# The hypergraph layer's 512-wide activations kept turned, their LayerNorm statistics from a ones column and turned sums of squares

### Which function is being tuned?

```python
# x: (128, 128, 256), adj: (128, 128, 128); four layers, each followed by
x = _layernorm(x + layer(x, adj, ...))
# the second layer, whose inside the change acts on:
def _L1_gnn_ref(x, adj, W1, b1, gamma, beta, W2, b2):
    def hypergraph_conv(x, adj, W, b):
        H = (adj != 0).astype(x.dtype)
        w = adj.reshape(N, -1)[:, :C]
        xw = jnp.einsum('ncd,hd->nch', x, W)
        Dn = jnp.einsum('nce,ne->nc', H, w)
        Dn = jnp.where(Dn > 0, 1.0 / Dn, 0.0)
        Be = H.sum(axis=1)
        Be = jnp.where(Be > 0, 1.0 / Be, 0.0)
        m = Be[:, :, None] * jnp.einsum('nce,nch->neh', H, xw)
        out = Dn[:, :, None] * jnp.einsum('nce,neh->nch', H, m)
        return out + b
    h = jax.nn.relu(hypergraph_conv(x, adj, W1, b1))     # 512 wide
    h = layer_norm(h, gamma, beta)
    y = hypergraph_conv(h, adj, W2, b2)                  # 256 wide
    return y + x
```

### Which lines change?

The two graphs of a pair go through `widen` together, with W1 as the fixed operand, so that the 512 features come out on the partitions (four chunks of 128) and the 2 x 128 nodes along the row. The transposes `turn_h` are gone. The inverse degree can no longer be a factor per partition: it is written to DRAM, read back spread over all partitions, and multiplied into K's columns on GpSimd (`kscale`) ahead of `kx`; `r1` loses its factor. ScalarE adds the bias and takes ReLU from PSUM, makes the high half, and later squares the tile in place; VectorE makes the low half and adds the four chunks of squares to one; TensorE transposes that sum, two transposes for a pair (`turn_q`), and VectorE reduces it. The sum of the activations comes out of `narrow` as a column of ones beside w2c. All five plans have a new order; the first pair's `ax` and `h1` are done in two halves with a bank each, and one of the six fills now stands at 27.05 of TensorE's plan and one at 202.46, where before two stood at its end (212.66 and 213.31). The branches for `ROWS_BY_PE` are unused, as it is 0.

```diff
 PE_PLAN = {
...
-    "kx": (31.25, 41.25, 64.16, 72.11, 87.95, 104.25, 111.58, 142.90),
-    "turn_h0": (44.38, 62.32, 77.62, 94.84, 105.12, 117.75, 134.04, 159.12),
-    "turn_h1": (50.43, 66.60, 81.30, 100.71, 110.71, 122.05, 137.19, 164.02),
-    "setup_fill3": 212.66,
-    "setup_fill1": 213.31,
+    "setup_fill0": 27.05,
+    "kx": (35.86, 49.69, 62.68, 75.62, 89.93, 102.85, 118.22, 138.66),
+    "turn_q": (57.92, 68.21, 83.31, 96.76, 107.69, 121.64, 134.04, 162.20),
+    "setup_fill5": 202.46,
...
+    "degree": (9.96, 31.41, 37.06, 50.01, 73.69, 86.38, 102.58, 121.21),
+    "kscale": (30.67, 48.28, 60.78, 73.09, 88.13, 100.58, 113.53, 135.87),
+    "deg_out": (10.67, 31.69, 46.55, 55.95, 74.11, 86.61, 102.95, 121.43),
+    "deg_in": (15.99, 36.47, 50.12, 59.51, 77.68, 90.17, 106.52, 125.00),
...
-            def widen(g, p):
-                bank = take(f"widen{g}", p)
+            def widen(half, p):
+                bank = take(f"widen{half}", p)
                 pe.wait_ge(*lo_made["hyp_w1T"])
                 after(pe, kx_lo, p)
-                rows_by(bank[:, 0:DH], kxT[p], hyp_w1T, g).then_inc(widen_ps.sem, 1)
-
-            def turn_h(g, p):
-                bank = take(f"turn_h{g}", p)
-                after(pe, relu_sb, p, g + 1)
-                for h in range(HC):
-                    last = turn(bank[:, h * N:(h + 1) * N], h_act[p][:, g, h * P:(h + 1) * P], ident[:])
-                last.then_inc(hT_ps.sem, 1)
+                for i in range(HC // 2):
+                    h = half * (HC // 2) + i
+                    for c in range(FC):
+                        last = mm3(bank[:, i * G * N:(i + 1) * G * N], part(hyp_w1T, ALL, c, slice(h * P, (h + 1) * P)),
+                                   part(kxT[p], ALL, c, ALL, ALL), start=(c == 0), stop=(c == FC - 1))
+                last.then_inc(widen_ps.sem, 1)
+
+            def turn_q(p):
+                bank = take("turn_q", p)
+                after(pe, squares_added, p)
+                for g in range(G):
+                    last = turn(bank[:, g * N:(g + 1) * N], h_act[p][:, 0, g * N:(g + 1) * N], ident[:])
+                last.then_inc(q_ps.sem, 1)
 
             def narrow(g, p):
...
-                    last = mm3(bank[:, 0:F], part(hT[p], ALL, g, h, ALL), part(w2c, ALL, h, ALL),
+                    last = mm3(bank[:, 0:F + 2], part(hT[p], ALL, h, g, ALL), part(w2c, ALL, h, ALL),
...
-            def relu(g, p):
-                after(act, h_pre, p, g + 1)
-                nc.scalar.activation(h_act[p][:, g, :], h_act[p][:, g, :], ACT.Relu).then_inc(relu_sb.sem, 1)
+            def relu(half, p):
...
+                for i in range(HC // 2):
+                    h = half * (HC // 2) + i
+                    last = nc.scalar.activation(h_act[p][:, h, :], bank_of(f"widen{half}", p)[:, i * G * N:(i + 1) * G * N],
+                                                ACT.Relu, bias=hyp_b1_col[:, h:h + 1])
+                last.then_inc(relu_sb.sem, 1)
...
+            def square(half, p):
+                after(act, hT_lo, p, half + 1)
+                rows = of_half(h_act[p], half)
+                nc.scalar.activation(rows, rows, ACT.Square).then_inc(squared.sem, 1)
...
-            def h_pre_(g, p):
...
-                v.scalar_tensor_tensor(h_act[p][:, g, :], bank_of(f"widen{g}", p)[:, 0:DH], deg_inv[p][:, g:g + 1],
-                                       hyp_b1_row[:], ALU.mult, ALU.add).then_inc(h_pre.sem, 1)
-
-            def stats_h(g, p):
-                after(dve, relu_sb, p, g + 1)
-                measure("lnh", p, g, h_act[p][:, g, :])
...
+            def add_squares(p):
+                h2 = h_act[p]
+                after(dve, squared, p)
+                v.tensor_tensor(h2[:, 0:2, :], h2[:, 0:2, :], h2[:, 2:4, :], ALU.add).then_inc(squares_added.sem, 1)
+                after(dve, squares_added, p, 1)
+                v.tensor_tensor(h2[:, 0, :], h2[:, 0, :], h2[:, 1, :], ALU.add).then_inc(squares_added.sem, 1)
+
+            def mean_square(p):
+                after(dve, q_ps, p)
+                after(dve, averaged["lnh"], q_mean.before(p), 2)
+                v.tensor_reduce(q_mean[p][:], bank_of("turn_q", p)[:, 0:G * N].rearrange("p (g n) -> p g n", g=G), AX.X,
+                                ALU.add).then_inc(q_mean_made.sem, 1)
...
+            def k_scale(p):
+                after(pool, deg_spread, p)
+                after(pool, k_sb, p)
+                scaled = kdeg[p][:, :, 0:N]
+                gp.tensor_tensor(scaled, scaled, deg_row[p][:].rearrange("p n g -> p g n"), ALU.mult).then_inc(k_scaled.sem, 1)
```

More of the change, by code:

```diff
@@ L26 @@
 FILLS = 6
+ROWS_BY_PE = 0
 P = 128
@@ new lines @@
+    "s2": (14.77, 22.12, 26.74, 38.34, 50.85, 53.89, 76.32, 91.56),
+    "setup_w3": 15.62,
+    "h2": (18.43, 24.54, 30.67, 41.22, 54.39, 66.40, 82.90, 93.71),
+    "s3": (23.42, 30.18, 37.43, 46.38, 65.59, 75.82, 95.18, 115.87),
+    "setup_w2_rows": 23.92,
+    "setup_hyp_w1T": 27.24,
+    "norm0": (34.36, 44.24, 56.36, 69.63, 85.86, 95.68, 112.40, 136.65),
+    "kx_hi": (36.93, 53.35, 63.85, 76.81, 91.06, 103.92, 120.14, 139.73),
[7 rows of a table added]
+    "setup_hops": 67.87,
+    "setup_w_s": 71.55,
+    "setup_w_qkv": 72.22,
[4 rows of a table added]
@@ new lines @@
+    "load": (0.50, 3.50, 4.00, 5.00, 22.42, 32.19, 36.97, 40.65),
+    "setup_vec_cols": 1.00,
+    "setup_w1": 1.50,
+    "setup_w2": 2.00,
+    "setup_w3": 5.50,
+    "setup_hyp_w2T": 6.00,
+    "deg_out": (10.67, 31.69, 46.55, 55.95, 74.11, 86.61, 102.95, 121.43),
+    "setup_b3": 11.67,
+    "setup_b2": 12.17,
+    "setup_dif_wvT": 13.17,
+    "setup_hyp_w1T": 14.17,
+    "setup_b1": 14.67,
+    "deg_in": (15.99, 36.47, 50.12, 59.51, 77.68, 90.17, 106.52, 125.00),
+    "setup_ab": 22.92,
+    "setup_spread": 24.39,
@@ new lines @@
+    "setup_bk": 32.69,
+    "setup_w_qkv": 50.62,
+    "setup_hops": 56.45,
+    "store": (166.11, 180.36, 182.80, 190.62, 201.74, 208.61, 210.28, None),
+    "store_0": (None, None, None, None, None, None, None, 212.69),
+    "store_1": (None, None, None, None, None, None, None, 213.57),
+    "score_out": (None, None, None, None, None, None, None, None),
+    "score_in": (None, None, None, None, None, None, None, None),
+    "s_row_out": (None, None, None, None, None, None, None, None),
+    "s_row_in": (None, None, None, None, None, None, None, None),
@@ L211, with __init__ @@
 }
 class Signal:
-    def __init__(self, sem, per_pair):
-        self.sem, self.per = sem, per_pair
+    def __init__(self, sem, per_pair, first=0):
+        self.sem, self.per, self.first = sem, per_pair, first
     def of(self, pair):
@@ L223, in at @@
     def at(self, pair, k=None):
-        return pair * self.per + (self.per if k is None else k)
+        return (pair - self.first) * self.per + (self.per if k is None else k)
 class DmaSignal:
     def __init__(self, sems, dmas):
-        self.sems, self.per = sems, 16 * dmas
+        self.sems, self.per, self.first = sems, 16 * dmas, 0
     def of(self, pair):
@@ L254, in after @@
 def after(eng, signal, pair, k=None):
-    if pair >= 0:
+    if pair >= signal.first:
         eng.wait_ge(signal.of(pair), signal.at(pair, k))
@@ L298, in sem, with signal @@
             return ctx.enter_context(nc.semaphore(name))
-        def signal(name, per_pair=1):
-            return Signal(sem(name), per_pair)
+        def signal(name, per_pair=1, first=0):
+            return Signal(sem(name), per_pair, first)
         def flat(a):
@@ L357, in graph_block_kernel @@
         deg_safe, deg_rec, deg_inv = (ring(n, 4, [P, G]) for n in ("deg_safe", "deg_rec", "deg_inv"))
+        deg_row = ring("deg_row", 2, [P, N, G])
+        score_row = ring("score_row", 2, [P, N, G])
+        s_rows = ring("s_rows", 2, [P, N, G])
+        deg_dram, score_dram, s_dram = (
+            Ring([nc.dram_tensor(f"{n}_dram{i}", (N, G), F32).ap() for i in range(2)]) for n in ("deg", "score", "s"))
         x1 = ring("x1", 3, [P, G, F])
         kxT = ring_halves("kxT", 1, [P, FC, G, N])
-        h_act = ring("h_act", 1, [P, G, DH])
-        hT = ring_halves("hT", 1, [P, G, HC, N])
+        h_act = ring("h_act", 1, [P, HC, G * N])
+        hT = ring_halves("hT", 1, [P, HC, G, N])
         h_w2 = ring("h_w2", 1, [P, G, F])
@@ L365, in graph_block_kernel @@
         x2T = ring_halves("x2T", 2, [P, FC, G, N])
+        q_mean, row_mean, mean_sq, q_var = (ring(n, 2, [P, G]) for n in ("q_mean", "row_mean", "mean_sq", "q_var"))
         qkv = ring("qkv", 2, [P, G, QKV])
@@ L391, in graph_block_kernel @@
         SHIFTED = ("ln0", "ln1", "ln2", "ln3")
[L392 to L393 removed]
+        stats = {n: ring(n + "_stats", 2, [P, G, 6]) for n in SHIFTED}
+        mean_var = {n: ring(n + "_mean_var", 2, [P, G, 2]) for n in SHIFTED}
         var_eps = {n: ring(n + "_var_eps", 2, [P, G]) for n in NORMS}
@@ L475, in graph_block_kernel @@
         setup_read = {"setup_w2_sums": (w2_rows_sb, 1), "setup_wa": (wa_sb, 2)}
```

(109 more changed lines are left out.)

336 lines of the change are left out of this document (177 added, 159 removed), and 159 rows, old and new, of tables (ACT_PLAN, DVE_PLAN, PE_PLAN, POOL_PLAN).

### What did one profiled run look like?

One profiled execution on the slowest core, in us unless ns is written; L12 is line 12 of the kernel. 1 busy time (PEld: TensorE's weight loads), 2 busy tenths in 40 slices (PEclk: granted clock), 3 DMA queues, 4 the chain that ended last, 5 costly groups with the idle time before them and its releaser, 6 DMA issues.

```text
span 223.7 us, 5137 instructions; the slowest of 8 cores (222.6 to 223.7 us)
## 1 busy us (share of the span) xinstructions
PE 215.3 (96%) x1592; PEld 204.9 (92%) x1592; DVE 161.5 (72%) x513; ACT 145.2 (65%) x339; POOL 124.0 (55%) x227
## 2 busy tenths in 40 slices
PE   7899999999999999999999999999999999999990
PEld 7897999999999999999999999999999999998980
DVE  0444548479565769759899877967879788996894
ACT  3347678677498458565758656755668588786740
POOL 2113576994985979874544793560375616254433
PEclk9999999999999999999999999999999999999998
DMA  4979448010000000000000000000000010011112
GB/s 109 234 208 293 95 121 254 14 47 0 3 0 0 4 0 0 4 0 0 0 4 1 3 0 0 4 1 0 3 0 23 29 47 0 4 48 48 50 47 94
DMA packets 9022, 10.03 MB, mean 45 GB/s; under 512 B 930, under 2 KB 7588, under 8 KB 8996
## 3 DMA queue, kind: packets, MB, share of 16 engines
q1 hardware_dynamic: 8996, 9.71, 15.4%
HBM read 7.61 MB, written 2.10 MB: 43 GB/s over the span
## 4 chain that ended last, share of the span: by engine, by line
PE 83%; issue 5%; DVE 4%; DMA 3%; POOL 2%; SPq 1%; ACT 0%; POOLq 0%; DVEq 0%
PE bank L577 19%; PE bank L578 18%; PE bank L579 18%; PE bank L592 9%; PE bank L700 3%; PE bank L715 3%; DMA x_in<-in_x 3%; PE bank L585 3%; PE bank L783 2%; PE bank L681 2%; PE bank L777 2%; PE bank L733 1%; DVE x L1164 1%; PE bank L615 1%; PE bank L741 1%
## 5 line engine op out<-in xcount | busy, mean ns | idle before, releaser
L1320 POOL TENSOR_SCALAR ln_var_eps<-ln_mean_var 128x2 f32<-128x2 f32 x31 | 7.1, 230 | 42.4 <-DVE ln_mean_var L1022 41.8
L838 ACT ACTIVATE x<-x,ln_shift,ln_rstd 128x256 f32<-128x256 f32 x48 | 26.3, 598 | 6.6 <-POOL ln_shift L1328 6.5
L1323 POOL TENSOR_TENSOR ln_rstd<-ln_var_eps,neg_half 128x2 f32<-128x2 f32 x31 | 22.3, 719 | 2.6
L577 PE MATMUL bank<-w_hop_hi,x3T_hi 128*128 128x256 f32 x64 | 19.0, 296 | 0.4 <-DVE x3T_lo L1030 0.4
L577 PE MATMUL bank<-w2c_hi,hT_hi 128*128 128x256 f32 x64 | 18.9, 296 | 0.0
L579 PE MATMUL bank<-w_hop_hi,x3T_lo 128*128 128x256 f32 x64 | 18.0, 281 | 0.0
L1016 DVE BATCH_NORM_STATS2 ln_stats<-x 128x6 f32<-128x256 f32 x48 | 17.8, 413 | 0.2
L578 PE MATMUL bank<-w_hop_lo,x3T_hi 128*128 128x256 f32 x64 | 17.9, 280 | 0.0
L579 PE MATMUL bank<-w2c_hi,hT_lo 128*128 128x256 f32 x64 | 17.9, 279 | 0.0
L578 PE MATMUL bank<-w2c_lo,hT_hi 128*128 128x256 f32 x64 | 17.9, 279 | 0.0
L1099 DVE SCALAR_TENSOR_TENSOR h_act<-bank,deg_inv,hyp_b_row 128x512 f32<-128x512 f32 x16 | 11.9, 742 | 7.6 <-issue 5.9
(11 more groups left out here) (180 smaller groups left out, 830.1 us busy)
## 6 DMA issues: line engine op xcount, KB each, us to landing
x_in<-in_x SPq DMA_DIRECT2D x8, 256.0 KB, 4.3
out<-y SPq DMA_DIRECT2D x7, 256.0 KB, 2.2
adjT<-in_adjT SPq DMA_DIRECT2D x8, 128.0 KB, 7.0
x<-in_w SPq DMA_DIRECT2D x3, 256.0 KB, 6.9
qkv<-in_w_hop SPq DMA_DIRECT2D x2, 384.0 KB, 6.1
y_pair<-in_hyp_w2T SPq DMA_DIRECT2D x1, 512.0 KB, 9.8
h_act<-in_hyp_w1T SPq DMA_DIRECT2D x1, 512.0 KB, 9.4
bk_rows<-in_dif_bk SPq DMA_DIRECT2D x1, 384.0 KB, 4.2
```

Source lines behind the costliest of these rows:

```text
L577: mm(dst, lhsT[0], rhs[0], start=start, stop=False)
L838: nc.scalar.activation(buf[p][:, g, :], buf[p][:, g, :], ACT.Identity, bias=shift[n][p][:, g:g + 1], scale=rstd[n][p][:, g:g + 1]).then_in ...
L1320: gp.tensor_scalar(var_eps[n][p][:], mean_var[n][p][:, :, 1], EPS, None, ALU.add).then_inc(averaged[n].sem, 1)
L1323: gp.tensor_tensor(rstd[n][p][:], var_eps[n][p][:], neg_half[:], ALU.pow).then_inc(rooted[n].sem, 1)
```

### How long did it take before?

| | kernel before |
|---|---|
| time, median of 3 | 225.9 us (225.7 to 227.1) |
| the profiled execution's own time | 225.47 us |
| its span, slowest core | 223.7 us (cores 222.6 to 223.7) |
| TensorE matmul busy | 215.3 us, 96% |
| TensorE weight loads busy | 204.9 us, 92% |
| VectorE busy | 161.5 us, 72% |
| ScalarE busy | 145.2 us, 65% |
| GpSimd busy | 124.0 us, 55% |
| mean granted TensorE clock, all cores | 0.994 to 1.000 of full speed |
| chain that ended last | TensorE 83%, issue 5%, VectorE 4%, DMA 3%, GpSimd 2% |

### What was predicted before the run?

TensorE was taken to bound the kernel, busy all 30.00 us between 60 and 90 us. Savings of 4.9 us, less 0.2 for `narrow` and 0.5 for a fill, gave 4.2 us net: 221.6 us, range 219.6 to 224.2.

### Did it help?

Run time went up by 0.85%.

The kernel became slightly slower, not faster: 229.43 us (median of 20 runs, 226.05 to 251.21) against 225.77 us for the kernel before (20 runs, 225.33 to 227.10). The ratio is 1.0085, with a 95% interval of 1.0064 to 1.0106; it is taken from the ten fastest of the changed kernel's runs, and as only one of the ten left out (251.21 us) shows a die at a low clock, it is the least that the change costs, where the two medians give 1.0162. The changed kernel also scatters more: apart from that one its times reach from 226.05 to 233.93 us. The prediction was 221.6 us, a ratio of 0.981.

The account below looks back on a forecast made before the run.

Parts of the forecast that it names:

- The step that failed: Inverse degree's trip through DRAM: long, but the plan puts `degree` about 12 steps of its numbers ahead of `kscale`.
- The gain of TensorE: TensorE's stream: fewer transposes, less the wider `narrow` and one moved fill; net 4.2 us less.
- The transposes: TensorE: 64 removed, 16 added; 48 x 0.09 = 4.2 us plus 0.7 for 8 groups, together 4.9 us saved.
- `widen` as twice as many matmuls of half the width: TensorE in `widen`: costs nothing, 0.24 us for a 512 wide matmul against 0.12 for a 256 wide one.
- The two extra columns in `narrow`: TensorE in `narrow`: two more columns add 192 x 0.12 x 2/256 = 0.2 us.
- The fill of six passes: TensorE: one fill moves from behind the last products into the full stretch, six passes at about 0.09, 0.5 us.
- VectorE: less work: VectorE loses 16 passes of 742 ns and 16 of statistics, gains two additions, a reduction and small operations.
- The rival: Trip or longer chain of squares makes TensorE wait 1 us per pair, 229.7 us; slower by over 1%: chance 0.06.

Follow-up runs that it names:

- the run with edited reads: The changed kernel with the spread read taken from a constant bias row and not waiting for the store to land: 230.71 us, ratio 1.0228.

### Why was the prediction wrong?

The forecast was 221.6 us, 1.9% faster. By the ratio the kernel is 0.85% slower, a miss of 2.75% or 6.2 us. The runs divide it: 4.3 us by the trips of the inverse degree through DRAM, and 1.9 us of a gain that was put too high. By the medians, 229.43 against 225.77 us, the loss is 1.6%.

**The main cause: the DRAM trips of the inverse degree, 1.9%.** With all eight store-and-read trips left out and the rest of the change kept, the kernel took 223.58 us, a ratio of 0.9895 to the kernel before; with them the ratio is 1.0085. The difference, 4.3 us (the ratios are known to 0.2 and 0.3%; by the medians of all runs it is 5.9 us), is more than the 2.4 us that all the rest brings.

**The step that failed** was: "The trip of the inverse degree through DRAM is long, but the plan puts `degree` about 12 steps of its numbers ahead of `kscale`." It trusted a lead in the plan, 11 to 24 of its numbers, to keep GpSimd, the row's one reader, from waiting, and it didn't ask what the trip does to everyone else that shares SyncE's queue and the DMA engines. Both went wrong:

- The lead wasn't enough on two of the three slowest cores. Each store waits until the row ahead has landed, so the trips stand in a line; on core 5 the fourth pair's store took 7.67 us to land and its read 9.36. GpSimd stood 3.5 us for that row, and TensorE 2.4 us for the scaled K; on core 4 TensorE stood 2.0 us for it, with a clock of 1.2 GHz for some 3.4 us behind. On the other cores GpSimd's waits for rows (0.8 to 6.1 us in all) cost TensorE little (0.6 us on core 1).
- SyncE issues in order. Between the loads it now waits for the degree, for the store's landing (7.2 us at the longest) and for the previous read's landing (7.1 us). The last layer's weights, issued at 33 us before, were issued at 62 us on core 1 (at 43 us with the trips left out) and took 12.28 us to land, where on core 3 of the kernel before the same weights took 5.1 and 7.0. The Trainium skill, page "DMA: Bandwidth & Descriptors", section "Anatomy of one DMA — SWDGE (gpsimd) path", says that DMA engines don't wait on semaphores, and that such a wait happens on the issuing sequencer before dispatch; SyncE's issues in this trace agree, with 7.2 us in which nothing behind the waiting one went out.
- A 1 KB store is not short here. It took 7.13, 5.83 and 7.67 us to land. The same section, written of transfers that GpSimd issues (here SyncE does), puts the fixed cost of a transfer at about 2 us, most of it the confirmation of the last byte, and surprisingly long towards HBM; these three landings took three to four times that, and the measurement decides.
- The first trip delays the loads that are queued between its store and its read. In the six profiled kernels that have it the weight W1 landed at 26.7 to 34.3 us, in the three changed kernels without it at 21.8 to 25.7; GpSimd's longest wait for its bias rows is 14.7 us with it and 7.0 without. W1's issue on SyncE, which comes before the read, took up to 10.9 us with it and up to 4.2 without, so the store of 1 KB has a part in this; by what way wasn't tested.
- ScalarE stood 5.5 us for the last layer's weights on core 1, and TensorE stood 2.35 us behind it, and then ran some 3.4 us at 1.2 GHz instead of 2.4. The same happened on all cores of the kernel before when only the load of its last weights was held back: it took 231.26 us, 2.4% more.
- The time is that of the slowest of eight cores. In the profiled run most cores were hardly slower than before (the median core 224.1 us against 223.3), but three took 225.4 to 225.7; which cores are the slow ones changes from run to run.

**When in the program the trips stand matters.** Without the trips of the first four pairs, which meet the loads of the first 75 us, the ratio was 0.9951: these four cost 1.3%, about 3.0 us. Without the very first trip alone it was 1.0009, so 0.8% belongs to it. What is left to the four late trips is 0.6%, 1.3 us, known to about 0.4%; the run that left out just these scattered from 228.44 to 236.13 us and doesn't bear it out.

**No single link of this chain carries the cost.** With the last weights issued early again the wait moved to the loads of x, and the kernel took 230.57 us (ratio 1.0193). With the read taken from 128 different kilobytes it took 227.39 us (1.0056), which gives back 0.3%, with an uncertainty of as much. With the landing wait avoided it took 230.71 us (1.0228). In the last two TensorE was busy from 75 to 90 us on every core, but the first store and the late W1 and bias rows were still there, and TensorE stood up to 3.2 us between 30 and 45 us, where the three kernels without the first trip lose 0.4 us on every core. How the 1.9% divides among the queue's order, the landing times and the added packets stays open.

**The gain of TensorE was right in kind and too large.** The net gain was put at 4.2 us; without trips it is 2.5 us on the median core (223.3 to 220.8) and 2.4 us in the time.

- The transposes, put at 4.9 us, were sized about right, if a little low. Their number fell from 64 to 16; two now take 0.13 us by their starts, not 0.18, and the matmul behind them 0.21, which makes the saving 5.3 us. Doing each of the 16 four times, in the kernel with early weights, cost 5.3 us for 48, 0.11 each, known to about 1.5 us. TensorE does set the pace.
- `widen` as twice as many matmuls of half the width cost nothing, as forecast: 0.11 to 0.12 us each against 0.24.
- The two extra columns in `narrow` were put at 0.2 us for 192 matmuls. They start 0.12 to 0.13 us apart where they started 0.12 apart, 0.004 us more in the mean, which makes about 0.8 us: four times the share of columns.
- The fill of six passes was put at 0.5 us and takes 0.67 us, 0.11 for each pass.
- By these sizes the net gain would be 3.8 us, and 1.3 to 1.4 are still missing. The trip-free kernel has small gaps of TensorE on every core where the kernel before has none: 0.4 us between 30 and 45 us, 0.2 between 60 and 75 and 0.2 between 120 and 150. On core 1 its waits for other engines are 1.1 us in all (the start left out), 0.9 of them for VectorE. Whether the new orders or VectorE's longer work make them was not tested.

**"VectorE: less work" was wrong.** Its busy time rose from 161.5 to 169.3 us. Scaling and statistics on 512 columns left it, but the two additions of squares take 1,012 and 675 ns for each pair, the reduction 416, and the new order gives VectorE eight low halves of about 0.9 us that GpSimd made before. It stays under TensorE's 213 us, so its load as a whole sets no limit; the small gaps above are what it may cost.

**The rival was named and given too little.** The way to a slower kernel, "the trip or the longer chain of squares shows as a new wait of TensorE", with 229.7 us, is what came (229.43 in the median), at a chance of 0.06. That the number fits so well is luck: by the ratio the time is 227.7 us, and the form was different, not 1 us for each of 8 pairs, but in the profiled run one stall of 2 to 2.4 us on three cores (for the trip's row on two of them, for the late weights on one), twice with a slower clock behind it.

### What carries over to other kernels?

- A small transfer that must wait for a result isn't priced by its bytes or by its own reader's wait alone. List every load behind it in the same in-order queue, and when each is needed; then ask what the slowest core will see.
- To take a factor from one axis to the other through DRAM in a stretch where loads still run cost here 1.3% for four early trips, 0.8% of it the first; the four late ones cost less, 0.6% by one difference that is known to 0.4%. Against the 2.4 us that the rest of the change brought, eight of them at 4.3 us were a loss. Price such a step by leaving it out with ones in its place: that run also gives what the rest of the change is worth.
- When a fault seems to be one late load, moving that load tests the story. Here the wait only changed its place; leaving the trips out then showed that they were the cause and the late weights one of their effects.
- Before reading a difference between two profiles as the work of an edit, look whether it stands ahead of the edited step. Here the issue of W1 stands ahead of the first read in the queue, so its 10.93 us in the run with edited reads was not the edit's work.

### What did the runs show of the hardware?

- A store of 1 KB to DRAM landed after 5.83 to 7.67 us in three cases read from the trace, and held the next issue of its queue for as long as 7.2 us. It is not always shorter where no loads run: from the store's issue to the read's it is 6.6 us at 82 and 95 us on core 1, but 2.9 and 3.5 us on core 6, where it was 5.3 to 7.5 earlier. The Trainium skill, page "DMA: Bandwidth & Descriptors", section "Latency and other measured facts", gives HBM's access latency as 0.2 us on average and 2 us at high load; the direction agrees with core 6 of this trace, but the sizes here are above both.
- Such a store among loads goes with late loads behind it: a load of 512 KB, issued some 4 us and more after it, landed at 26.7 to 34.3 us on 48 cores of six kernels, and at 21.8 to 25.7 us on 24 cores of three kernels without that trip (the first read, behind the load in the queue, may add to it).
- Reading one kilobyte 128 times keeps the DMA engines busy two to three times as long as reading 128 different ones: a share of 0.14 against 0.05 at the same 13 GB/s on core 1, and 0.11 to 0.30 against 0.05 to 0.10 on the eight cores.
- Issuing a DMA can itself be slow: that of W1, among other loads, took 0.5 to 6.3 us on SyncE on the cores of the kernel after and 10.93 us in another kernel, against 0.3 to 0.5 us for most.
- After a stall of 2.35 us, TensorE ran at full clock for some 0.7 us more and then at half of it for some 3.4 us. The stall's real price on that core was thus well above its own length. A stall of 1.99 us on core 4 was followed by half clock for some 3.4 us as well, but one of 2.40 us on core 5 left the clock full, so the length of the stall alone doesn't decide it.
